# A vision tower with a Mamba block: softplus cubic, skip connection, gate and casts moved between engines

## The chip, the cores and the metric

One Trainium2 chip, all 8 cores. The batch of 64 images is split in eight, and each core runs the same program on 8 images. The metric is the device time in microseconds of the slowest core. Engines: TensorE (PE, with its weight loads PEld), VectorE (DVE), ScalarE (ACT), GpSimd (POOL), and SyncE (SP), which starts the DMAs.

## The reference, cut to what matters

Images become 14 x 14 patches plus one class token, 197 tokens of 128 features. Then come a bidirectional Mamba block with a feed-forward part, a mixture of experts, a Fourier mixing layer and layer norms, with residuals. The change lies in the Mamba block, which runs once forward and once backward (d = 0, 1) over 256 inner channels and 16 states:

```
xc = silu(conv(x) + conv_b)
dbc = xc @ xproj.T                       # 8 ranks, 16 of B, 16 of C
dt = softplus(dbc[:, :8] @ dt_w.T + dt_b)
per token:  h = exp(dt * A) * h + (dt * xc) * B ;  y = sum over states of h * C
y = (y + xc * Dp) * silu(z)              # skip connection, then the gate
return y @ out_w.T
```

Softplus is computed as max(x, 0) + log(1 + exp(-|x|)). With u = exp(-|x|), the logarithm is one ScalarE logarithm of the part of u above a small edge, plus a polynomial without a constant term in v = min(u, edge).

## The kernel before, in words

A core holds four groups (G = 4) of two images, 394 token columns (T); the 256 channels are two halves of 128 partitions, so a full tile is 128 x 788. Features lie on partitions, tokens along the row.

The program is a row of blocks: `tokens` (patches to tokens, and the preparation of the first scan unit), `layers` (the scan, and then the experts), `mix` and `finish`. In `layers` a unit is one direction of one group, (n, d), eight units in the order (0,0), (0,1), (1,0) and so on. A unit has 16 steps k, one state each. The text calls units with d = 0 forward and with d = 1 backward.

Each engine has its own program in the order it is written, and engines meet at semaphores. In step k of a unit:

- GpSimd multiplies `dtx` by the state's row of B (`drive`, L1578), up to four states ahead (RING = 4), into `db`.
- ScalarE computes the decays exp(dt * A), two halves per state, mostly into PSUM (`decay_half`, L1412). PSUM has room for three halves, so a decay waits for an earlier scan. The decays of states 8 and 9, and of 1 and 2 in later backward units, go to SBUF instead.
- VectorE runs the scan (L1671) into `hst`, then the read-out (L1682), which multiplies the state before it by C and writes `hc`.
- TensorE broadcasts the C row of a state over the partitions (`spread_c`, L1258) into one PSUM bank, and adds up the states by multiplying `hc` by the identity (`add`, L1267) into `y_ps`. An fp32 product is two hardware instructions, so the two halves are four.

While a unit scans, the next one is prepared in the same steps: TensorE's convolution (`conv`, steps 2 and 4), ScalarE's copy of it (`copy_conv`, L342, steps 3 and 5) between two decays, SiLU with two table loads at step 6, the projection (`project_pe`, step 7), at step 8 the casts of B and C (`project_dve`, L428, L433) and ScalarE's copy of the ranks (L375), at steps 9 to 11 the exponential and logarithm of softplus (`project_act`), at steps 11 to 13 its polynomial on VectorE (L437 to L454), and at steps 13 and 14 GpSimd's part (`project_pool`): the low part of the split B and C (L412), `dtx` = dt * xc (L417) and a reset of the first column. `dt` and `dtx` must be there before the next unit's first drive and decays.

Between the steps stand the parts that finish earlier units: the skip connection on VectorE at step 2 of the following unit (`skip`, L1691, two instructions, reading `y_ps`), the gate on GpSimd at step 5 (`gate`, L1584), the output product on TensorE at step 10 (L1288), norms on ScalarE at steps 11 and 12 and on GpSimd at step 13 (L1593, L1605), and for groups 1 to 3 the feed-forward part at the start of backward units (L1304 to L1315 on TensorE, gelu on ScalarE, L1484). `y_ps` is one accumulator, so the first sum of a unit waits until the skip has read it.

After the last unit VectorE runs the last skip, GpSimd splits the second expert weight (`split_w2_pool`, L987) and then runs the last gate, and the last output product stands between the expert chunks (0, 3) and (0, 4) on TensorE. Each expert chunk goes from TensorE to ScalarE (gelu, L1062), VectorE (weights, L1110 to L1118), ScalarE and GpSimd (splits, L1077 and L1083) and back to TensorE.

Of the kernel before, what the change touches and what calls it, by code (L numbers as in the profile page):

```python
# [15 lines left out]
P = 128  # L16
D = 128
# [27 lines left out]
EDGE = 1.0 / 31.0  # L45
# [142 lines left out]
def scan_front(ctx, nc, S):  # L188
# [3 lines left out]
    def sb(name, shape, dt=F32):  # L192
# [176 lines left out]
    def project_act(act, n, d, k):  # L369

        if k == 8:
# [4 lines left out]
                .then_inc(s.dtr.sem, 1)  # L376
        elif k == 9:
# [13 lines left out]
        elif k == 12:  # L391
# [3 lines left out]
            nc.scalar.activation(bc[32:64, d], res1[32:64], ACT.Copy).then_inc(s.second.sem, 1)  # L395

# [25 lines left out]
    def project_dve(dve, n, d, k):  # L422

        step = lambda i: s.poly.at(n, 5 * d + i)
        if k == 8:
            dve.wait_ge(s.xp.sem, s.xp.at(n, d + 1))
            dve.wait_ge(s.cb.sem, s.cb.at(n - 1, NS * (d + 1)))
            nc.vector.tensor_copy(bc[:, d], M.A[0:96, 0:T]).then_inc(s.bc1.sem, 1)  # L428
# [6 lines left out]
        elif k == 11:  # L435
            dve.wait_ge(s.softplus.sem, s.softplus.at(n, 4 * d + 2))
            nc.vector.tensor_scalar(v[:], dtx[:, d], EDGE, None, ALU.min).then_inc(s.poly.sem, 1)  # L437
            dve.wait_ge(s.poly.sem, step(1))
            dve.wait_ge(s.softplus.sem, s.softplus.at(n, 4 * d + 3))
            nc.vector.scalar_tensor_tensor(out=dtx[:, d], in0=v[:], scalar=-4.0 / 3.0, in1=v[:],  # L440
                                           op0=ALU.add, op1=ALU.mult).then_inc(s.poly.sem, 1)
        elif k == 12:
            dve.wait_ge(s.poly.sem, step(2))
            nc.vector.scalar_tensor_tensor(out=dtx[:, d], in0=dtx[:, d], scalar=2.0, in1=v[:],
                                           op0=ALU.add, op1=ALU.mult).then_inc(s.poly.sem, 1)
            dve.wait_ge(s.poly.sem, step(3))
            nc.vector.scalar_tensor_tensor(out=dtx[:, d], in0=dtx[:, d], scalar=-4.0, in1=v[:],
                                           op0=ALU.add, op1=ALU.mult).then_inc(s.poly.sem, 1)
        elif k == 13:
# [3 lines left out]
            dve.wait_ge(s.poly.sem, step(5))  # L453
            nc.vector.scalar_tensor_tensor(out=dt[:, d], in0=dtx[:, d], scalar=-0.25, in1=mag[:],  # L454
# [8 lines left out]
def tokens(nc, S, I, M):  # L463
# [3 lines left out]
    with ExitStack() as ctx:  # L467
# [160 lines left out]
        def _(act):  # L628
# [9 lines left out]
            def step(n, i, p, live):  # L638
# [9 lines left out]
                for c in range(CH):  # L648
# [1578 lines left out]
```

## Time and profile before

| | us |
|---|---|
| median of 3 runs | 714.28 (713.84 to 715.53) |
| the profiled execution | 714.1 |
| span of its slowest core (core 2) | 712.3 |
| spans of the eight cores | 706.5 to 712.3 |
| VectorE busy | 608.9 (85%) |
| TensorE busy | 539.9 (76%) |
| ScalarE busy | 407.2 (57%) |
| GpSimd busy | 377.6 (53%) |

The profiled execution took 1.8 us more than the span of its slowest core. Busy shares are means over stages with different limits: the first scan of `layers` starts at 103.30, the last read-out of the last unit at 548.06, and the experts follow. A row of the order of time has the start, the duration, the engine, the line, the operation, output and inputs, a count (several like instructions in a row are merged), and in brackets how long the engine had been idle before it and which instruction released it. Where an instruction's duration is longer than that of its like, it waited for something while it was already counted as busy.

### The profile page before, as it was taken

The numbers are of one execution on the slowest core, as the hardware profiler recorded it, in microseconds if no ns is written. First come the engines' busy times: TensorE is split into PE (matmuls) and PEld (weight loads), VectorE is DVE, ScalarE is ACT, GpSimd is POOL, SyncE is SP. The second block draws the span as 40 slices with busy tenths as digits, with TensorE's granted clock in tenths as the row PEclk, the third lists the DMA queues.
The fourth block names the chain that finished last, engine by engine and source line by source line (L and its number), as shares of the span: only waits on it lengthen the run. The fifth ranks groups of instructions, "written<-read, shape, count | busy, mean of one in ns | idle before, by whom it ended". The sixth has DMA issues, their size and how long they took to land. (4 is left out here: it accounts for less than half of the span.)

```text
span 712.3 us, 7428 instructions; the slowest of 8 cores (706.5 to 712.3 us)
## 1 busy us (share of the span) xinstructions
PE 539.9 (76%) x2149; PEld 345.8 (49%) x2149; DVE 608.9 (85%) x844; ACT 407.2 (57%) x720; POOL 377.6 (53%) x271
## 2 busy tenths in 40 slices
PE   4858946758858859878859868859677888979846
PEld 4847723325325426435425434424334667868644
DVE  6999459999999998999997999999987677989812
ACT  4224645735746756755756765756723576765713
POOL 2634246468378388668469649648523434333101
PEclk9889988989989999979999999988979998999987
DMA  8610351410510510310410140230000940000031
GB/s 245 210 47 1 96 154 54 124 59 1 135 47 1 138 46 1 137 46 2 122 60 1 52 133 0 80 118 0 0 1 0 299 173 2 0 1 1 1 90 46
DMA packets 13415, 48.55 MB, mean 68 GB/s; under 512 B 1638, under 2 KB 5163, under 8 KB 12478
## 3 DMA queue, kind: packets, MB, share of 16 engines
q1 hardware_dynamic: 12238, 47.29, 21.7%
q10 hardware_dynamic: 1136, 0.79, 0.4%
q8 instruction: 17, 0.28, 0.2%
q14 instruction: 24, 0.20, 0.1%
HBM read 46.01 MB, written 2.06 MB: 67 GB/s over the span
## 5 line engine op out<-in xcount | busy, mean ns | idle before, releaser
L1578 POOL TENSOR_TENSOR mb_rings<-scan 128x788 f32<-128x788 f32 x128 | 228.6, 1801 | 74.4 <-DVE mb_rings L1671 68.4
L1267 PE MATMUL mb_ps<-mb_rings,ident 128*128 128x394 f32 x512 | 216.2, 548 | 3.2 <-DVE mb_yd L1691 2.9
L1671 DVE TENSOR_TENSOR_SCAN mb_rings<-mb_ps,mb_rings 128x788 f32<-128x788 f32 x106 | 189.9, 1792 | 12.0 <-ACT mb_ps L1412 11.7
L1412 ACT ACTIVATE mb_ps<-scan,neg_a 128x394 f32<-128x394 f32 x212 | 117.8, 583 | 130.9 <-DVE mb_rings L1671 130.7
L1267 PEld LDWEIGHTS mb_ps<-mb_rings,ident 128*128 128x128 f32 x512 | 105.0, 211 | 55.2 <-issue 18.1
L1258 PE MATMUL mb_ps<-mb_bc,sel 96*128 96x394 bf16 x128 | 46.3, 361 | 109.4 <-DVE mb_rings L1682 106.4
L1682 DVE TENSOR_TENSOR mb_rings<-mb_rings,mb_ps 128x788 f32<-128x788 f32 x128 | 121.5, 949 | 8.0 <-issue 4.5
L1258 PEld LDWEIGHTS mb_ps<-mb_bc,sel 96*128 96x128 bf16 x128 | 12.6, 98 | 173.7 <-DVE mb_rings L1682 163.6
L1083 POOL TENSOR_TENSOR ex_gl<-mb_rings,ex_gh 128x394 fp32r<-128x394 f32 x31 | 35.3, 1139 | 62.5 <-ACT ex_gh L1077 62.5
L1671 DVE TENSOR_TENSOR_SCAN mb_rings<-scan,mb_rings 128x788 f32<-128x788 f32 x22 | 49.5, 2252 | 0.0
L693 POOL TENSOR_TENSOR tk_pl<-tk_pix,tk_ph 128x392 fp32r<-128x392 f32 x24 | 25.2, 1057 | 41.8 <-ACT tk_ph L654 35.5
L1062 ACT ACTIVATE mb_rings<-mb_ps,cols 128x394 f32<-128x394 f32 x64 | 35.6, 585 | 11.1 <-PE mb_ps L1012 10.9
L412 POOL TENSOR_TENSOR mb_bc<-mb_rest,mb_part 32x394 bf16<-32x394 f32 x8 | 7.4, 926 | 55.0 <-ACT mb_part L394 45.8
L1077 ACT ACTIVATE ex_gh<-mb_rings 128x394 fp32r<-128x394 f32 x31 | 16.5, 531 | 28.8 <-DVE mb_rings L1114 28.5
L1110 DVE TENSOR_SCALAR ex_gh<-mb_rings,ew 128x197 fp32r<-128x197 f32 x48 | 24.6, 554 | 8.3 <-ACT mb_rings L1062 8.2
L1010 PE MATMUL mb_ps<-mb_xh,mb_wh 128*128 128x394 f32 x64 | 28.3, 442 | 2.3 <-ACT mb_rings L1062 2.2
L1010 PE MATMUL mb_conv_ps<-ex_gh,mb_wl 128*128 128x394 f32 x64 | 24.1, 377 | 7.7 <-DVE ex_gl L1118 6.1
L654 ACT ACTIVATE tk_ph<-tk_pix 128x392 fp32r<-128x392 f32 x24 | 12.2, 527 | 29.3 <-PE tk_tok_ps L570 28.7
L417 POOL TENSOR_TENSOR scan<-scan,mb_xc 128x788 f32<-128x788 f32 x8 | 14.8, 1846 | 24.0 <-DVE scan L454 24.0
L1412 ACT ACTIVATE scan<-scan,neg_a 128x394 f32<-128x394 f32 x44 | 25.3, 612 | 0.0
L2037 POOL TENSOR_TENSOR fi_res<-fi_res,h 128x394 f32<-128x394 f32 x3 | 3.1, 1022 | 40.2 <-DVE fi_res L2047 40.2
L1011 PE MATMUL mb_ps<-mb_xl,mb_wh 128*128 128x394 f32 x64 | 22.7, 354 | 0.0
(305 smaller groups left out, 1171.4 us busy)
## 6 DMA issues: line engine op xcount, KB each, us to landing
scan<-b_rows SPq DMA_DIRECT2D x32, 788.0 KB, 6.7
scan<-in_modes_w SPq DMA_DIRECT2D x4, 2048.0 KB
tk_pix<-in_pixels SPq DMA_DIRECT2D x4, 1176.0 KB, 9.4
mw<-in_moe_w SPq DMA_DIRECT2D x2, 1024.0 KB
scan<-in_tok_w SPq DMA_DIRECT2D x3, 384.0 KB, 6.3
mw<-in_taps SPq DMA_DIRECT2D x1, 1024.0 KB
out<-fi_res SPq DMA_DIRECT2D x4, 197.0 KB, 2.7
by_mode<-mx_rows SPq DMA_DIRECT2D x2, 256.0 KB, 2.7
```

What stands on the lines that cost most here:

```text
L693: nc.gpsimd.tensor_tensor(pl[:, c], pix[:, 1 - p, c], ph[:, c], ALU.subtract)\
L1010: nc.tensor.matmul(out, high, rows_h, start=first, stop=False)
L1011: nc.tensor.matmul(out, high, rows_l, start=False, stop=False)
L1062: nc.scalar.activation(g[:, (n * N + c) % HELD], up_ps(u), ACT.Gelu, bias=col(S, "moe_b1", c))\
L1083: nc.gpsimd.tensor_tensor(gl[:, (n * N + c) % HELD], g[:, (n * N + c) % HELD], gh[:, (n * N + c) % HELD], ALU.subtract).then_inc(s.low_p.s ...
L1110: ins = nc.vector.tensor_scalar(of(gh, c, b), of(g, c, b), weight(n, c, b), None, ALU.mult)
L1258: nc.tensor.matmul(c_ps[:, 0:T], S.sel[:, NS + k:NS + k + 1].to_broadcast([96, D]), bc[:, d], start=True, stop=True).then_inc(s.cb.sem, 1)
L1267: mm = nc.tensor.matmul(y_ps[:, half, 0:T], S.ident[:], hc[:, k % RING, half], start=(k == 0), stop=(k == NS - 1))
L1412: return nc.scalar.activation(out, dt[:, d, half], ACT.Exp, scale=S.neg_a[:, d, half, k:k + 1])
L1578: nc.gpsimd.tensor_tensor(db[:, k % RING], dtx[:, d], bs[:, k].unsqueeze(1).to_broadcast([P, 2, T]), ALU.mult).then_inc(s.db.sem, 1)
L1671: nc.vector.tensor_tensor_scan(hst[:, k % RING].rearrange("q h t -> q (h t)"), decays.place(S, (n, d, k)), db[:, k % RING].rearrange("q h ...
L1682: nc.vector.tensor_tensor(hc[:, k % RING], hst[:, k % RING], c_ps[:, 0:T].unsqueeze(1).to_broadcast([P, 2, T]), ALU.mult).then_inc(s.hc.se ...
```

## The change

Five edits.

- Softplus: the quartic of v (four scalar_tensor_tensor, of which the last also adds the rest) becomes a cubic, scale * ((v + shift)^2 + rest) * v. The square is a ScalarE instruction (`square_act`) at step 12, into `dtx`, which then holds the value that VectorE reads at step 13. The edge moves from 1/31 to 1/40. VectorE keeps the minimum at step 11, the addition of max and logarithm at step 12, and two scalar_tensor_tensor at step 13.
- Skip: xc * Dp is no longer computed by VectorE. Four diagonal matrices are made by ScalarE ahead of the first decays, and TensorE starts the accumulation of every unit with two products of a diagonal and xc, ahead of the sum of state 0 and behind the wait for `y_ps`.
- Gate: VectorE multiplies `y_ps` by silu(z) in one 128 x 788 instruction at step 2 of the following unit, where the skip was; GpSimd's gate goes, at step 5 and behind the split of the expert weight.
- B and C: the first cast (L428) moves from VectorE to ScalarE, behind the copy of the ranks; VectorE's subtraction waits for it.
- Semaphores follow: `yd` goes; what waited for it waits for `yz` (the gate) or `ys` (the sums).

```diff
-            nc.vector.tensor_copy(bc[:, d], M.A[0:96, 0:T]).then_inc(s.bc1.sem, 1)
+            act.wait_ge(s.cb.sem, s.cb.at(n - 1, NS * (d + 1)))
+            nc.scalar.activation(bc[:, d], M.A[0:96, 0:T], ACT.Copy).then_inc(s.bc1.sem, 1)
...
+    def square_act(act, n, d):
+        act.wait_ge(s.poly.sem, s.poly.at(n, 3 * d + 1))
+        act.wait_ge(s.softplus.sem, s.softplus.at(n, 4 * d + 3))
+        nc.scalar.activation(dtx[:, d], v[:], ACT.Square, bias=S.log_shift[:]).then_inc(s.square.sem, 1)
...
         elif k == 13:
+            dve.wait_ge(s.square.sem, s.square.at(n, d + 1))
+            nc.vector.scalar_tensor_tensor(out=dtx[:, d], in0=dtx[:, d], scalar=LOG_REST, in1=v[:],
+                                           op0=ALU.add, op1=ALU.mult).then_inc(s.poly.sem, 1)
+            dve.wait_ge(s.poly.sem, s.poly.at(n, 3 * d + 3))
+            nc.vector.scalar_tensor_tensor(out=dt[:, d], in0=dtx[:, d], scalar=LOG_SCALE, in1=mag[:],
                                            op0=ALU.mult, op1=ALU.add).then_inc(s.dt.sem, 1)
...
                 if k == 0:
-                    pe.wait_ge(s.yd.sem, s.yd.at(n, 2 * d))
+                    pe.wait_ge(s.yz.sem, s.yz.at(n, d))
+                    pe.wait_ge(diag_made.sem, 2 * d + 2)
+                    for half in range(2):
+                        nc.tensor.matmul(y_ps[:, half, 0:T], diag[:, 2 * d + half], xc[:, d, half], start=True,
+                                         stop=False)
...
+                    if ahead and k == 12:
+                        M.square_act(act, *following(n, d))
                     if ahead:
                         M.project_act(act, *following(n, d), k)
...
+            for i in range(4):
+                nc.scalar.activation(diag[:, i], S.ident[:], ACT.Copy, scale=col(S, f"skip{i // 2}", i % 2))\
+                    .then_inc(diag_made.sem, 1)
             M.clear_edges(act)
...
-            def skip(n, d):
+            def gate(n, d):
                 dve.wait_ge(s.ys.sem, s.ys.at(n, NS * (d + 1)))
...
+                dve.wait_ge(s.zs.sem, s.zs.at(n, 2 * d + 2))
+                y, z = (x.rearrange("q h (b t) -> q h b t", b=PAIR) for x in (y_ps[:, :, 0:T], zs[:, d]))
+                nc.vector.tensor_tensor(z, y[:, :, :, ::-1] if d else y, z, ALU.mult).then_inc(s.yz.sem, 1)
```

## Rows read from the trace of the kernel before

**Rows 1.** Window, length, busy us (instructions): PE, PEld, DVE, ACT, POOL; clock, DMA.
```profile
213.00:268.00 55.00, 40.91 (x132) 22.29 (x132) 52.34 (x44) 36.19 (x62) 38.19 (x25) 0.97 0.21 60
```

**Rows 2.** VectorE's instructions grouped by line and shape: count, busy us, mean ns.
```profile
L1682 DVE TENSOR_TENSOR mb_rings<-mb_rings,mb_ps 128x788 f32<-128x788 f32 x128 | 121.5, 949 | 8.0 <-issue 4.5 <-PE mb_ps L1258 3.5
...
L447 DVE SCALAR_TENSOR_TENSOR scan<-scan 128x788 f32<-128x788 f32 x8 | 13.2, 1646 | 0.3
...
L451 DVE SCALAR_TENSOR_TENSOR scan<-scan 128x788 f32<-128x788 f32 x8 | 11.0, 1374 | 0.0
L1691 DVE SCALAR_TENSOR_TENSOR mb_yd<-mb_xc,cols,mb_ps 128x394 f32<-128x394 f32 x16 | 9.3, 620 | 2.6 <-PE mb_ps L1267 2.6
...
L440 DVE SCALAR_TENSOR_TENSOR scan<-scan 128x788 f32<-128x788 f32 x8 | 7.8, 979 | 0.7 <-ACT scan L387 0.5
L454 DVE SCALAR_TENSOR_TENSOR scan<-scan 128x788 f32<-128x788 f32 x8 | 7.8, 979 | 0.3
```

**Rows 3.** VectorE in order of time, single rows of several stretches.
```profile
112.86 0.95 DVE L1682 TENSOR_TENSOR mb_rings<-mb_rings,mb_ps 128x788 f32<-128x788 f32 x1
...
234.91 0.55 DVE L428 CAST mb_bc<-mb_conv_ps 96x394 bf16<-96x394 f32 x1
...
245.20 1.79 DVE L1671 TENSOR_TENSOR_SCAN mb_rings<-mb_ps,mb_rings 128x788 f32<-128x788 f32 x1
...
248.78 1.74 DVE L447 SCALAR_TENSOR_TENSOR scan<-scan 128x788 f32<-128x788 f32 x1
...
280.40 1.80 DVE L1671 TENSOR_TENSOR_SCAN mb_rings<-mb_ps,mb_rings 128x788 f32<-128x788 f32 x1 [2.05 <-ACT mb_ps L1412]
...
317.93 1.80 DVE L1671 TENSOR_TENSOR_SCAN mb_rings<-mb_ps,mb_rings 128x788 f32<-128x788 f32 x1
...
552.28 3.81 DVE L1110 TENSOR_SCALAR ex_gh<-mb_rings,ew 128x197 fp32r<-128x197 f32 x2
```

**Rows 4.** GpSimd in order of time, single rows of three stretches.
```profile
248.76 0.93 POOL L412 TENSOR_TENSOR mb_bc<-mb_rest,mb_part 32x394 bf16<-32x394 f32 x1 [6.55 <-ACT mb_part L394]
...
252.42 1.72 POOL L1578 TENSOR_TENSOR mb_rings<-scan 128x788 f32<-128x788 f32 x1
256.06 1.84 POOL L417 TENSOR_TENSOR scan<-scan,mb_xc 128x788 f32<-128x788 f32 x1 [1.93 <-DVE scan L454]
...
316.15 1.71 POOL L1578 TENSOR_TENSOR mb_rings<-scan 128x788 f32<-128x788 f32 x1
...
554.10 1.86 POOL L1584 TENSOR_TENSOR mb_zs<-mb_yd,mb_zs 128x788 f32<-128x788 f32 x1
```

**Rows 5.** ScalarE in order of time, steps 8 and 12 of one unit.
```profile
234.84 0.49 ACT L375 ACTIVATE mb_ranks<-mb_conv_ps 24x394 f32<-24x394 f32 x1
...
248.15 0.53 ACT L394 ACTIVATE mb_part<-mb_rest 32x394 bf16<-32x394 f32 x1
```

**Rows 6.** ScalarE's instructions grouped by line: the logarithm of softplus.
```profile
L387 ACT ACTIVATE scan<-scan,past_edge 128x788 f32<-128x788 f32 x8 | 7.6, 952 | 0.3
```

**Rows 7.** TensorE in order of time: token stage, first unit, two openings, experts.
```profile
89.61 0.93 PE L622 MATMUL tk_var_ps<-scan,mean 128*128 128x394 f32 x2 [0.59 <-ACT scan L660]
...
108.94 2.83 PE L1267 MATMUL mb_ps<-mb_rings,ident 128*128 128x394 f32 x4
111.56 0.54 PE L1258 MATMUL mb_ps<-mb_bc,sel 96*128 96x394 bf16 x1
...
217.57 0.34 PE L1258 MATMUL mb_ps<-mb_bc,sel 96*128 96x394 bf16 x1 [0.98 <-DVE mb_rings L1682]
...
276.94 0.34 PE L1258 MATMUL mb_ps<-mb_bc,sel 96*128 96x394 bf16 x1
277.12 1.49 PE L1267 MATMUL mb_ps<-mb_rings,ident 128*128 128x394 f32 x4
278.45 0.33 PE L1258 MATMUL mb_ps<-mb_bc,sel 96*128 96x394 bf16 x1
...
556.11 2.07 PE L1288 MATMUL mb_ps<-mb_zs,woc 128*128 128x394 f32 x4 [2.82 <-POOL mb_zs L1584]
```

More of the change, by code:

```diff
@@ L44 @@
 EPS = 1e-5
-EDGE = 1.0 / 31.0
+EDGE = 1.0 / 40.0
+LOG_SCALE, LOG_SHIFT, LOG_REST = 0.32417043595703454, -0.7710677386096155, 2.4902512143021154
 RESET = 1e15
@@ L208, in scan_front @@
         xp=2, bc1=2, res1=2, part2=2,
-        second=2, third=2, dtr=2, dtp=4, dx=4, softplus=8, poly=10, dt=2, dtx=2, copied=4, reset=2,
+        second=2, third=2, dtr=2, dtp=4, dx=4, softplus=8, poly=6, square=2, dt=2, dtx=2, copied=4, reset=2,
         db=2 * NS, da_early=1, da_late=1, da_sbuf=1, st=2 * NS, cb=2 * NS, hc=2 * NS, ys=2 * NS,
-        yd=4, yz=2, h2=1, up=4, gl=4, hn=1, sums=1)
+        yz=2, h2=1, up=4, gl=4, hn=1, sums=1)
     b_out = Signal(ctx, nc, "mb_b_out", 2, 16)
@@ L437, in project_dve @@
             nc.vector.tensor_scalar(v[:], dtx[:, d], EDGE, None, ALU.min).then_inc(s.poly.sem, 1)
[L438 to L441, printed above, removed]
         elif k == 12:
[L443 to L449, printed above, removed]
             dve.wait_ge(s.softplus.sem, s.softplus.at(n, 4 * d + 4))
@@ L452, in project_dve @@
                                            op0=ALU.max, op1=ALU.add).then_inc(s.poly.sem, 1)
-            dve.wait_ge(s.poly.sem, step(5))
-            nc.vector.scalar_tensor_tensor(out=dt[:, d], in0=dtx[:, d], scalar=-0.25, in1=mag[:],
+        elif k == 13:
+            dve.wait_ge(s.square.sem, s.square.at(n, d + 1))
[3 more added lines that the diff above has]
+            nc.vector.scalar_tensor_tensor(out=dt[:, d], in0=dtx[:, d], scalar=LOG_SCALE, in1=mag[:],
                                            op0=ALU.mult, op1=ALU.add).then_inc(s.dt.sem, 1)
@@ L459, in scan_front @@
     M.project_act, M.project_pool, M.project_dve = project_act, project_pool, project_dve
+    M.square_act = square_act
     return M
@@ L1625, in unit @@
                         norm(LN_X, n - 2)
-                    elif k == 5 and (n, d) != units[0]:
-                        gate(*preceding(n, d))
                     elif k == 8 and d == 1 and n:
@@ L1650, in _ @@
             E.split_w2_pool(pool)
-            gate(G - 1, 1)
             late = {"norm_b": LN_B, "norm_ff": LN_FF, "norm_x": LN_X}
@@ L1683, in read_out @@
                                         c_ps[:, 0:T].unsqueeze(1).to_broadcast([P, 2, T]), ALU.mult).then_inc(s.hc.sem, 1)
-            def skip(n, d):
+            def gate(n, d):
                 dve.wait_ge(s.ys.sem, s.ys.at(n, NS * (d + 1)))
-                dve.wait_ge(s.yz.sem, s.yz.at(n, d))
-                for half in range(2):
-                    out = images(yd[:, half])
-                    nc.vector.scalar_tensor_tensor(out=out[:, :, ::-1] if d else out, in0=images(xc[:, d, half]),
-                                                   scalar=col(S, f"skip{d}", half),
-                                                   in1=images(y_ps[:, half, 0:T]),
-                                                   op0=ALU.mult, op1=ALU.add).then_inc(s.yd.sem, 1)
+                dve.wait_ge(s.zs.sem, s.zs.at(n, 2 * d + 2))
+                y, z = (x.rearrange("q h (b t) -> q h b t", b=PAIR) for x in (y_ps[:, :, 0:T], zs[:, d]))
+                nc.vector.tensor_tensor(z, y[:, :, :, ::-1] if d else y, z, ALU.mult).then_inc(s.yz.sem, 1)
             def half_sum(n):
@@ L1719, in unit @@
                     if k == 2 and (n, d) != units[0]:
-                        skip(*preceding(n, d))
+                        gate(*preceding(n, d))
                     scan(n, d, k)
@@ L1740, in _ @@
             read_out(G - 1, 1, NS - 1)
-            skip(G - 1, 1)
+            gate(G - 1, 1)
             token_sums(G - 2)
```

18 lines of the change are left out of this document (8 added, 10 removed).

## The prediction, made before the result was known

> **What bounds the kernel now.** I read the stages first (busy time by window), then the groups of VectorE by line, then the order of time of each engine around one unit. The window of one whole scan unit shows VectorE busy 52.3 of 55 us, against 41 for TensorE, 36 for ScalarE, 38 for GpSimd [rows 1]. So between 103 and 552 us a microsecond taken off VectorE comes off the span, unless another engine has become late meanwhile. Two facts qualify this. First, some VectorE instructions last longer than their work: of five 128x788 scalar_tensor_tensor (stt) per unit three take 0.98 us, the fourth 1.65 and the fifth 1.37 on average [rows 2]. In the order of time the fourth starts at 248.78 and lasts 1.74 us, while GpSimd works from 248.76 to 249.69; 0.83 us after GpSimd's end it ends too [rows 3, 4]: it waited for GpSimd's instruction. Second, VectorE idles at a few places, up to 2.05 us at step 5 of a unit, behind a ScalarE copy that waits for TensorE's convolution [rows 3].
>
> **The change, part by part.** Sums are against the profiled execution, 714.1 us (span 712.3 and 1.8 around it); the median shown, 714.28, is 0.2 above.
>
> *Softplus cubic.* Five stt become three, eight times, seven of them inside the scan. Their five groups hold 13.2, 11.0 and three times 7.8 us (the first and the last of the three stand there), 47.6 in all [rows 2]; three plain ones of 0.98 would be 23.5. Of the difference, 24.1, at least 2.0 belong to the unit that is prepared in the token stage, so the seven others lose at most 22.1 us: 13.7 of removed work (14 x 0.98) and 8.4 of stalls. The square goes to ScalarE, between the decays and the copy at 248.15; with a bias operand it should last about as long as the logarithm of the same size, 0.95 us [rows 5, 6]. So it ends at about 249.1 with the old times, while VectorE, after scan 12 (end 246.99), a read-out, the magnitude stt, scan 13 and a read-out, asks for it 0.9 + 0.9 + 1.7 + 0.9 = about 4.3 us after that end (starts overlap the ends before them by 0.1), at 251.25 [rows 2, 3]. Two microseconds of slack: the new wait is hidden.
>
> But the stalls are not simply gone. The square pushes everything behind it on ScalarE back by 0.86, and with it GpSimd's chain: the low part of bc, the norms, drive 15 (252.42), then dt times x (256.06), which had waited 1.93 us for VectorE [rows 4]. Two of the three remaining stt now ask for their inputs where these run. From no stall to one whole drive, 1.72, in each unit gives 0 to 12.0 us; I take 0.9, what the fourth stt waited, so 6.3. (The Trainium skill, "SBUF — State Buffer", section "Who interferes with whom", says that a VectorE instruction with two SBUF inputs and a GpSimd one that reads SBUF exclude each other for the whole instruction, and the later one blocks. The trace agrees in the 1.74 against 0.98. By that page alone each of the three can block for a drive, 36 us in seven units, an estimate from the same 1.72.)
>
> GpSimd's chain then limits the start of the next unit. In backward units the next unit's first drive ends at 317.86, and the scan that uses it starts at 317.93 [rows 3, 4]. So from the last stt on, GpSimd has no slack there, and what its drive 15 ends later than that stt is lost. Today it is 1.93 early; the square takes 0.86 of that, the earlier stt about 1.0, and if GpSimd itself waits 0.85 for a stt, it is 0.8 late. Three units do so, two of them more, since ScalarE already waits for TensorE's output product at step 11. Forward units have slack before the next scan and a gelu wait after it that hides the rest. I take 3 us, bounds 0 and 5.
>
> *Cast of B and C to ScalarE.* VectorE's 0.55 us (0.59 from start to start) goes, but its next instruction waits for ScalarE. There the copy of the ranks starts at 234.84, VectorE's cast at 234.91 [rows 3, 5]: the two are level. The new copy follows 0.39 later and takes about 0.5, so the subtraction starts 0.92 instead of 0.59 after the old cast's start: 0.33 lost in the five units like this one, 1.7 us. In the other two the scan behind it stalls for GpSimd anyway, at no cost. Bounds: 4.1 gained (7 x 0.59, if ScalarE is early) and 2.3 lost.
>
> *Skip and gate.* Two stt of 0.62, 1.07 from start to start, become one product of a PSUM and an SBUF operand, 788 wide; the read-out has that form and takes 0.95 [rows 2], so 0.2 less. TensorE gets four more fp32 instructions per unit; a group of four lasts 1.49 us, and the broadcast behind it starts 1.33 after it (277.12 to 278.45) [rows 7]. In regular openings (of the forward units and the first backward one) the broadcast behind the sums of state 0 waits 0.98 for VectorE, at 217.57 [rows 7]. That hides 1.0 of the 1.33, the shorter gate most of the rest: zero. In the openings of backward units of groups 1 and 2 TensorE does not pause from the down products to the broadcast at 276.94, and VectorE's scan already waits 2.05 us at the end of that chain [rows 3, 7]. There the 1.33 is exposed, twice. The last unit has no convolution and hides it. With 0.2 back: 2.5 us lost; bounds 0, and 9.3 (7 x 1.33). GpSimd's gate leaves GpSimd, which was waiting soon after; no VectorE work with two SBUF inputs stood beside it, so nothing inside the loop.
>
> *Start.* In the token stage the square sits ahead of the ScalarE square for which TensorE waits 0.59 [rows 7]: 0.85 lost. The four diagonals on ScalarE come ahead of the first decays; the copy of the ranks, three times as wide, takes 0.49 [rows 5], so I take 0.2 each, 0.8. In the first unit four of TensorE's instructions take 2.83 us instead of 1.49 [rows 7], so the four new ones add about 2.6 ahead of the broadcast at 111.56, which the read-out needs at 112.86 [rows 3, 7]: 1.3 stays. Together 2.9; bounds 0.8 and 4.
>
> *End of the scan.* GpSimd's last gate starts only at 554.10, behind its split of expert weights. TensorE waits 2.82 us for it, to 556.11, and the expert chunks behind stand still; VectorE's first weighting, started at 552.28, lasts 3.81 us, to 556.1 [rows 3, 4, 7]. With the gate on VectorE at once, GpSimd is free at 554.1 and TensorE never stops. That is 1.9 for VectorE and up to 3.9 for the chunk behind the product; I take 3.2, bounds 0 and 4.
>
> Sum: 22.1 - 6.3 - 3.0 - 1.7 - 2.5 - 2.9 + 3.2 = 8.9, so 714.1 - 8.9 = 705.2, and 705.4 for the median.
>
> **The rivals.**
>
> *The whole VectorE saving arrives.* The stt slip between GpSimd's instructions, and its chain keeps up: without the 6.3 and the 3.0 the gain is 18.2, giving 695.9 + 0.2 = 696.1. For it: the first of the three moves to step 12, ahead of GpSimd's first op there. Against: the fifth stt, at step 13, stalled too, 1.37 on average [rows 2].
>
> *GpSimd's chain takes the gain.* If every unit loses 1.15 us at its end rather than three of them one, the 3.0 is 8, and with a tail worth 2 the gain is 2.7: 711.4 + 0.2 = 711.6. For it: no slack in backward units. Against: forward units have some.
>
> *Slower by port stalls.* Place: the two stt of step 13. Mechanism: each finds a GpSimd drive just started and waits 1.72, so 24.1 us instead of 6.3: 8.9 slower than the profiled 714.1, 723.2 for the median. It decides from 2.2 us of stall per unit, and shows as slower from 2.5. For it: drive 15 and the norms move into just that place. Against: no stt in the rows waited over 1 us, and two drives seldom stand back to back there. (By the rule of the Trainium skill above, this happens only where GpSimd issues first both times.)
>
> *The change does not do what it says.* ScalarE, not VectorE, would set steps 8 and 13: if the square came 3 us late instead of 2 early, seven units lose 21 more and nothing is gained. The order of time speaks against it by two microseconds.
>
> **How the numbers follow.** The forecast, 701 to 709: 0.55. The whole saving, 696 to 701: 0.18. GpSimd's chain, 709 to 714: 0.15, a third of it within 0.3%. Port stalls: 0.06. Late square: 0.06, half of it within 0.3%, a third faster, the rest slower. The range 698 to 712 leaves out the better half of the second case and the tails. A measurement of this kernel can tell about 0.3%, 2.1 us, from no change. Within it I put 0.08: 0.05 from the GpSimd chain, 0.03 from the late square. Slower 0.07, faster 0.85.
>
> **What would show it.** Right: two stt fewer per unit; the square ending before VectorE asks; one stt of step 13 at about 1.9 us; scan 5 of the backward units waiting about 3.4 us for ScalarE instead of 2.05; the subtraction of step 8 waiting about 0.9 for ScalarE; TensorE's output product of the last unit at 553 less the gain so far, with no wait on GpSimd. The forecast is wrong if the stt of step 13 all stand at 0.98 and no scan at step 0 waits for GpSimd (too slow a forecast), or if both stand near 2.7 or VectorE waits for the square (too fast).

## The result, and the profile after

The changed kernel takes 707.81 us (median of 4 runs, 707.48 to 708.72) against 714.89 for the kernel before beside it: ratio 0.9907, 95% interval 0.9894 to 0.9921, a gain of 7.1 us. A second measurement, beside later runs, gave 0.9914 (0.9892 to 0.9936). The forecast was 705.4, 8.9 faster.

In many of the runs below, pairs of neighbouring cores stood at a granted clock of 0.88 to 0.90, where the others had 0.91 to 0.94, and were some 5 to 10 us longer, so that beside each median stand numbers over cores above 0.905 alone. Those are the median span of such cores over all runs of a kernel, and, in one profiled execution each, the mean start of the first scan, the mean loop (from there to the start of the last skip or gate) and the mean tail (from there to VectorE's last end), over the two to eight such cores that it has.

| kernel | median of its runs | ratio to before (95%) | median core span | first scan | loop | tail |
|---|---|---|---|---|---|---|
| before | 714.3 to 714.9 | 1 | 710.5 | 104.3 | 446.5 | 155.6 |
| changed | 707.81 | 0.9907 (0.9894 to 0.9921) | 704.5 | 106.4 | 441.2 | 152.7 |
| changed, again | 708.24 | 0.9914 (0.9892 to 0.9936) | 704.4 | 106.0 | 440.5 | 153.1 |
| softplus part alone | 708.22 | 0.9881 (0.9844 to 0.9918) | 700.1 | 105.3 | 436.4 | 156.6 |
| skip and gate part alone | 718.27 | 1.0043 (1.0014 to 1.0072) | 714.3 | 105.5 | 451.7 | 155.1 |
| changed, cast back on VectorE | 705.51 | 0.9881 (0.9859 to 0.9903) | 701.9 | 106.5 | 438.1 | 153.0 |
| changed, no diagonal products | 709.46 | 0.9915 (0.9887 to 0.9943) | 700.5 | 106.5 | 436.6 | 152.8 |
| changed, products at step 14 | 710.15 | 0.9956 (0.9925 to 0.9986) | 706.2 | 105.9 | 439.8 | 155.9 |
| changed, square at step 11 | 715.24 | 0.9978 (0.9945 to 1.0011) | 706.4 | 106.2 | 444.1 | 153.1 |
| changed, drive 15 early | 711.41 | 0.9937 (0.9909 to 0.9965) | 705.0 | 106.5 | 442.0 | 152.5 |
| changed, drive 15 behind the min | 709.41 | 0.9898 (0.9852 to 0.9945) | 698.4 | 106.1 | 433.5 | 153.8 |
| the last, cast back | 703.07 | 0.9823 (0.9799 to 0.9847) | 696.9 | 106.4 | 432.9 | 153.6 |
| softplus part and drive 15 behind the min | 697.19 | 0.9773 (0.9745 to 0.9801) | 692.4 | 105.0 | 428.0 | 155.2 |
| drive 15 behind the min, cast back, three edits more | 708.10 | 0.9891 (0.9867 to 0.9916) | 700.8 | 105.2 | 437.3 | 153.9 |

The experiments are compared by core span and loop. The medians do not tell all of them apart: the softplus part alone, the cast on VectorE, the run without products and the first two with drive 15 moved have ratios whose intervals overlap the changed kernel's. The runs come from more than one chip; beside them the kernel before had a core span of 710.4 to 710.7 each time.

Of the change, the loop gained 5.3 to 6.0 us, the tail 2.5 to 2.9, and the start lost 1.7 to 2.1. The two slowest cores alone would mislead: core 2 before has by chance the longest tail of its eight (158.1), so its trace beside core 3 after reads as 4.4 us from the loop and 6 from the tail.

VectorE's groups after (slowest core; line, operation, tiles, count, busy us and mean ns, idle ahead of them and its releasers), the answer to [rows 2]:

```profile
L1675 DVE TENSOR_TENSOR_SCAN mb_rings<-mb_ps,mb_rings 128x788 f32<-128x788 f32 x106 | 189.7, 1790 | 20.4 <-ACT mb_ps L1419 10.8 <-POOL mb_rings L1590 9.3
...
L452 DVE SCALAR_TENSOR_TENSOR scan<-scan 128x788 f32<-128x788 f32 x8 | 11.6, 1455 | 0.3
...
L449 DVE SCALAR_TENSOR_TENSOR scan<-scan 128x788 f32<-128x788 f32 x8 | 8.7, 1091 | 0.0
...
L1694 DVE TENSOR_TENSOR mb_zs<-mb_ps,mb_zs 128x788 f32<-128x788 f32 x8 | 7.8, 974 | 3.8 <-PE mb_ps L1274 3.8
L445 DVE SCALAR_TENSOR_TENSOR scan<-scan 128x788 f32<-128x788 f32 x8 | 7.8, 970 | 1.2 <-ACT scan L393 1.2
...
L438 DVE TENSOR_TENSOR mb_rest<-mb_conv_ps,mb_bc 96x394 f32<-96x394 f32 x8 | 4.5, 565 | 7.2 <-ACT mb_bc L379 7.2
```

The five stt groups of [rows 2] are three, 28.1 us instead of 47.6. In return two waits are new: 9.3 us of scans waiting for GpSimd's drive, and 7.2 of the subtraction waiting for ScalarE's cast. Of the first, 7.3 us a core stand at scan 0, in six units; the rest is step 5, which waited as long for ScalarE before (8.0 in all, now 8.1), and where the two end together. In the mean over cores VectorE's busy time in the loop fell by 20.6 us and its idle time rose by 15.3.

The end of a forward unit after, the one of [rows 3 to 5] at 245 to 258: VectorE, then GpSimd, then ScalarE in order of time.

```profile
247.29 1.79 DVE L1675 TENSOR_TENSOR_SCAN mb_rings<-mb_ps,mb_rings 128x788 f32<-128x788 f32 x1
...
253.33 0.97 DVE L449 SCALAR_TENSOR_TENSOR scan<-scan 128x788 f32<-128x788 f32 x1
254.34 1.55 DVE L452 SCALAR_TENSOR_TENSOR scan<-scan 128x788 f32<-128x788 f32 x1
...
262.03 1.80 DVE L1675 TENSOR_TENSOR_SCAN mb_rings<-mb_ps,mb_rings 128x788 f32<-128x788 f32 x1 [1.00 <-POOL mb_rings L1590]
```

```profile
252.18 0.92 POOL L421 TENSOR_TENSOR mb_bc<-mb_rest,mb_part 32x394 bf16<-32x394 f32 x1 [6.87 <-ACT mb_part L397]
253.98 1.06 POOL L1600 TENSOR_TENSOR mb_cg<-mb_cg,mb_sq 128x394 f32<-128x394 f32 x1 [0.88 <-ACT mb_sq L1478]
255.17 1.45 POOL L1612 TENSOR_TENSOR mb_h<-mb_cg 128x394 f32<-128x394 f32 x1
256.58 1.71 POOL L1590 TENSOR_TENSOR mb_rings<-scan 128x788 f32<-128x788 f32 x1
258.25 1.85 POOL L426 TENSOR_TENSOR scan<-scan,mb_xc 128x788 f32<-128x788 f32 x1
260.17 0.10 POOL L428 MEMSET scan<- 128x4 f32 x1
260.28 1.71 POOL L1590 TENSOR_TENSOR mb_rings<-scan 128x788 f32<-128x788 f32 x1
```

```profile
250.61 0.94 ACT L404 ACTIVATE scan<-scan,log_shift 128x788 f32<-128x788 f32 x1
251.57 0.53 ACT L397 ACTIVATE mb_part<-mb_rest 32x394 bf16<-32x394 f32 x1
```

Counted from the scan of step 12 (245.20 before, 247.29 after), ScalarE's copy starts at +4.28 instead of +2.95, drive 15 at +9.29 instead of +7.22, and the last stt ends at +8.60. Before, dt times x waited 1.93 us for it and began at +10.86. Now dt is ready 2.26 earlier, and GpSimd, which had been 1.93 us early, is 2.36 late (255.89 to 258.25). Scan 0 of the next unit starts as the first drive ends. The square itself ends at 251.55, 1.8 us before VectorE asks. Of the 2.07 us by which drive 15 comes later, 1.33 are the copy's. The rest is GpSimd's own: its two norm instructions ahead of the drive last 1.06 and 1.45 us beside VectorE's two stt, and before they took 0.89 each:

```profile
250.56 0.89 POOL L1593 TENSOR_TENSOR mb_cg<-mb_cg,mb_sq 128x394 f32<-128x394 f32 x1 [0.87 <-ACT mb_sq L1471]
251.57 0.89 POOL L1605 TENSOR_TENSOR mb_h<-mb_cg 128x394 f32<-128x394 f32 x1
```

### The profile page after: what moved, and what is told of

It is laid out like the page before. It is cut to its first block and busy times, and to the rows that moved or that the text cites. A ratio compares the mean times of both kernels' runs of the same rounds, so it can differ in the third digit from the quotient of the medians.

```text
span 705.6 us, 7457 instructions; the slowest of 8 cores (702.7 to 705.6 us)
## 1 busy us (share of the span) xinstructions
PE 545.8 (77%) x2181; PEld 351.2 (50%) x2181; DVE 584.7 (83%) x813; ACT 419.1 (59%) x740; POOL 370.1 (52%) x263
## 5 line engine op out<-in xcount | busy, mean ns | idle before, releaser
L1274 PE MATMUL mb_ps<-mb_rings,ident 128*128 128x394 f32 x512 | 211.1, 537 | 1.3 <-DVE mb_rings L1686 1.3
L1675 DVE TENSOR_TENSOR_SCAN mb_rings<-mb_ps,mb_rings 128x788 f32<-128x788 f32 x106 | 189.7, 1790 | 20.4 <-ACT mb_ps L1419 10.8
L1419 ACT ACTIVATE mb_ps<-scan,neg_a 128x394 f32<-128x394 f32 x212 | 118.0, 583 | 116.4 <-DVE mb_rings L1675 106.0
L1675 DVE TENSOR_TENSOR_SCAN mb_rings<-scan,mb_rings 128x788 f32<-128x788 f32 x22 | 50.6, 2299 | 0.0
L653 ACT ACTIVATE tk_ph<-tk_pix 128x392 fp32r<-128x392 f32 x24 | 12.2, 528 | 29.7 <-PE tk_tok_ps L569 29.3
L1111 DVE TENSOR_SCALAR ex_gh<-mb_rings,ew 128x197 fp32r<-128x197 f32 x48 | 21.6, 491 | 7.0 <-ACT mb_rings L1063 6.8
L1419 ACT ACTIVATE scan<-scan,neg_a 128x394 f32<-128x394 f32 x44 | 25.2, 611 | 0.0
L1600 POOL TENSOR_TENSOR mb_cg<-mb_cg,mb_sq 128x394 f32<-128x394 f32 x12 | 14.1, 1171 | 18.8 <-ACT mb_sq L1478 17.5
L1012 PE MATMUL mb_conv_ps<-ex_gl,mb_wl 128*128 128x394 f32 x64 | 22.6, 353 | 0.0
```

Source lines behind the costliest of these rows:

```text
L1012: nc.tensor.matmul(out, high, rows_l, start=False, stop=False)
L1111: ins = nc.vector.tensor_scalar(of(gh, c, b), of(g, c, b), weight(n, c, b), None, ALU.mult)
L1274: mm = nc.tensor.matmul(y_ps[:, half, 0:T], S.ident[:], hc[:, k % RING, half], start=False, stop=(k == NS - 1))
L1419: return nc.scalar.activation(out, dt[:, d, half], ACT.Exp, scale=S.neg_a[:, d, half, k:k + 1])
L1675: nc.vector.tensor_tensor_scan(hst[:, k % RING].rearrange("q h t -> q (h t)"), decays.place(S, (n, d, k)), db[:, k % RING].rearrange("q h ...
```

## The experiments

Edits are to the changed kernel where nothing else is said.

**The softplus part alone, on the kernel before.** The diff is the part of the change from `EDGE` to `square_act` and the three stt; cast, skip and gate stay as before.

> The kernel before with the softplus part alone (square on ScalarE, three stt instead of five); cast, skip and gate as before. Theory A (the square and the earlier stt leave GpSimd's chain - low part of bc, norm, drive 15, dt times x, first drive - late, and scan 0 of the next unit pays for it): the stt groups shrink by about 17.7 us over the loop, 7 to 9 us come back as VectorE waiting for GpSimd's drive at scan 0, 0.9 goes at the start: 8 to 10 us faster than before, about 705 to 707. Rival B (the saving arrives, and what ate it are the cast and the diagonal products): no scan waits for a drive, 15 to 17 us faster, 698 to 700.

Measured: core span 700.1 against 710.5, 10.4 less, and the loop 10.1 less. The waits are those of the whole change (core 2, what VectorE waited for: total us, times, longest):

```profile
DVE mb_rings L1675 <- ACT mb_ps L1414: 11.0, 8, 2.3
...
DVE mb_rings L1675 <- POOL mb_rings L1582: 7.3, 6, 1.4
```

At scan 0 it is 7.3 us, as in the whole change. Theory A holds, with a gain just above its 8 to 10: GpSimd's lateness comes with this part, by itself. But 700.1 is also less than the whole change's 704.4, so by core span the other two parts cost (the medians, 708.22 and 707.81, do not show it).

**The skip and gate part alone, on the kernel before.** Diagonals, `add`, `gate` and the semaphores; five stt and VectorE's cast as before.

> The kernel before with the skip and gate part alone (diagonal products on TensorE, gate as one VectorE product read from PSUM); five stt and VectorE's cast as before. Theory A: 1.3 us saved on VectorE, about 3 us in the tail because TensorE no longer stands for GpSimd's last gate, against about 1.5 at the start (diagonals, first products) and 1.5 to 3 at the openings and the last unit's routing: within 2 us of the kernel before, no wait of scan 0 for a drive. Rival B (the diagonal products are what ate the gain): 4 to 6 us slower than before.

Measured: 3.8 us slower by core span, 3.4 by median; rival B is nearer. The loop is 5.2 longer, the start 1.2 later. VectorE's read-outs wait 5.3 us longer than before (12.2 a core instead of 6.9); here as in the other kernels nearly every such wait ends 0.09 us after TensorE's broadcast of C, so it is for TensorE, also where the profile names no releaser. The tail gained only 0.5; on six of its eight cores GpSimd's split of expert weights began 0.9 to 1.4 us before the last gate, not 2.76 as in the changed kernel, and these six have the longer tails (154.1 to 156.4, against 153.4 and 153.6).

**Drive 15 early.** GpSimd idles 6.87 us ahead of the low part of bc; the drive is put there (the wait of that instruction moves with it, from 15 drives to 16).

```
+                    if k == 13:
+                        drive(n, d, 15)        # and no longer at k == 14
```

> The changed kernel with GpSimd's drive 15 issued ahead of the low part of bc (its inputs and its buffer are there by then, GpSimd idles 6.9 us in that place), so that dt times x follows the norms at once. Theory A: the waits of scan 0 for a drive (8.8 us a core in the loop) go; some of it comes back as a wait for ScalarE's decays, which step 5 already shows: 5 to 8 us faster than the changed kernel, 700 to 703. Rival B (another chain stands right behind GpSimd's, so that its lateness costs nothing): under 2 us faster, 706 or more.

Measured: core span 705.0 against 704.4. That is rival B's number, but not for its reason. The waits of scan 0 (7.3 us; the 8.8 of the expectation have step 5 in them) are gone. But VectorE's min of step 11 rose from 3.9 to 10.5 us in the loop. Its group, and one instance with GpSimd's drive beside it (core 0):

```profile
L442 DVE TENSOR_SCALAR scan<-scan 128x788 f32<-128x788 f32 x8 | 11.1, 1388 | 5.5 <-ACT scan L388 5.5
```
```profile
247.16 1.50 DVE L442 TENSOR_SCALAR scan<-scan 128x788 f32<-128x788 f32 x1
```
```profile
246.51 1.72 POOL L1590 TENSOR_TENSOR mb_rings<-scan 128x788 f32<-128x788 f32 x1 [0.86 <-DVE mb_rings L1677]
```

The drive ends at 248.23, the min at 248.66, 0.43 later; alone it takes 0.56. It waited for GpSimd, although it has one SBUF input only. (The Trainium skill, "SBUF — State Buffer", section "Who interferes with whom", counts `tensor_scalar` in a 2-port mode among the instructions that contend; the trace agrees, with 1.50 against 0.56.) So what GpSimd's chain won was paid at the port, 6.6 us at the min. (Two more sums moved, and nearly cancel: scans last 4.4 us less and read-outs wait 5.7 longer; the run behind the min has both again.) That left open whether a place without a price exists.

**The square one step earlier.** ScalarE runs it behind the relu of step 11 instead of behind the decays of step 12.

```
-                    if ahead and k == 12:
+                    if ahead and k == 11:      # behind project_act
                         M.square_act(act, *following(n, d))
```

> The changed kernel with the square issued one step earlier on ScalarE, behind the relu of step 11, where ScalarE idles about 0.6 us, instead of behind the decays of step 12. Theory A1 (the square's 0.94 us ahead of the copies is what makes GpSimd's chain late): the copies and the chain come about 0.6 us earlier, 7 or 8 waits of scan 0 shrink by that: 3 to 4.5 us faster than the changed kernel. Theory A2 (the chain is late mostly because the stt behind scan 12 and 13 are gone and dt is ready sooner, and the chain stands on the output product and its norm): under 1.5 us.

Measured: core span 706.4, 2.0 slower, outside both. Again the waits of scan 0 shrank (7.3 to 0.6 us) and the price went to the port: GpSimd's instructions now run where VectorE's two stt of step 13 stand (core 0):

```profile
L452 DVE SCALAR_TENSOR_TENSOR scan<-scan 128x788 f32<-128x788 f32 x8 | 13.7, 1713 | 0.3
...
L449 DVE SCALAR_TENSOR_TENSOR scan<-scan 128x788 f32<-128x788 f32 x8 | 12.2, 1529 | 0.0
```

They hold 25.9 us against 20.3 in the changed kernel. The read-outs wait 4.4 us longer for TensorE too, as they do in the other runs in which scan 0 no longer waits. The means of this run are of two cores.

**Drive 15 behind the min.** As the run with the drive early, but the drive waits until the min is done.

```
+                    if k == 13:
+                        if ahead:
+                            a, e = following(n, d)
+                            pool.wait_ge(M.s.poly.sem, M.s.poly.at(a, 3 * e + 1))
+                        drive(n, d, 15)
```

> The changed kernel with drive 15 ahead of the low part of bc, as in the run before, but behind VectorE's min of step 11, so that it runs beside a scan and a read-out that have a PSUM operand. Theory E (the earlier drive won 6.0 us at scan 0 and lost 6.6 on the min, which lasted 1.5 us instead of 0.56 because GpSimd held the port; beside a scan it costs nothing): the min back at 0.56, scan 0 waits under 3 us in all, 4 to 6 us faster than the changed kernel. Rival F (another chain is right behind, the freed time comes up as a wait elsewhere): under 1.5 us.

Measured: core span 698.4, 6.0 less, and the loop 7 to 7.7 less: theory E. The groups and the places (slowest core):

```profile
L449 DVE SCALAR_TENSOR_TENSOR scan<-scan 128x788 f32<-128x788 f32 x8 | 7.8, 970 | 0.0
...
L442 DVE TENSOR_SCALAR scan<-scan 128x788 f32<-128x788 f32 x8 | 4.5, 560 | 5.5 <-ACT scan L388 5.5
```
```profile
243.74 1.71 POOL L1590 TENSOR_TENSOR mb_rings<-scan 128x788 f32<-128x788 f32 x1 [2.14 <-DVE scan L442]
...
254.90 1.84 POOL L426 TENSOR_TENSOR scan<-scan,mb_xc 128x788 f32<-128x788 f32 x1
...
256.92 1.72 POOL L1590 TENSOR_TENSOR mb_rings<-scan 128x788 f32<-128x788 f32 x1
```

The min is back at 0.56, and the drive runs beside a scan that reads PSUM, at no price. The first drive of the next unit ends at 258.64, before VectorE is there, and no scan 0 waits for GpSimd. Against the run with the drive early, 6.6 of the loop's 8.5 us are the min. Against the changed kernel two sums moved beside the 7.3 us at scan 0. The scans' own time fell by 4.3 us in the mean, all of it in the scans whose decays lie in SBUF, while those with decays in PSUM kept theirs. And the read-outs wait 5.3 us longer for TensorE's broadcasts. The changed kernel, then this run (core 3 of each):

```profile
L1686 DVE TENSOR_TENSOR mb_rings<-mb_rings,mb_ps 128x788 f32<-128x788 f32 x128 | 121.4, 949 | 6.6 <-issue 3.6 <-PE mb_ps L1261 1.5 <-DVE mb_rings L1675 1.3
L1675 DVE TENSOR_TENSOR_SCAN mb_rings<-scan,mb_rings 128x788 f32<-128x788 f32 x22 | 50.6, 2299 | 0.0
```
```profile
L1680 DVE TENSOR_TENSOR_SCAN mb_rings<-mb_ps,mb_rings 128x788 f32<-128x788 f32 x106 | 189.8, 1791 | 13.8 <-ACT mb_ps L1419 11.1 <-POOL mb_rings L1590 2.0 <-DVE mb_rings L1691 0.3
L1691 DVE TENSOR_TENSOR mb_rings<-mb_rings,mb_ps 128x788 f32<-128x788 f32 x128 | 121.7, 950 | 15.1 <-issue 9.1 <-DVE mb_rings L1680 3.7 <-PE mb_ps L1261 2.1
L1680 DVE TENSOR_TENSOR_SCAN mb_rings<-scan,mb_rings 128x788 f32<-128x788 f32 x22 | 47.3, 2148 | 0.0
```

So GpSimd's late drives stalled scans of the openings too, and a part of VectorE's wait at scan 0 had covered a wait for TensorE.

**The cast back on VectorE.** The copy of `M.A` into `bc` and its waits return to `project_dve`, step 8.

> The changed kernel with the cast of B and C on VectorE again. Theory G (the cast's 3.9 us on VectorE are dearer as 7.2 us of waits for ScalarE, and ScalarE's own chain gets 0.5 us a unit back): 1.5 to 3.5 us faster than the changed kernel. Rival H (the wait only takes the place of later ones at steps 9 and 0, so the place of the cast is worth nothing either way): within 1 us.

Measured: core span 701.9, 2.5 less; ratio 0.9881 against 0.9914: theory G. VectorE casts for 3.9 us more, and the 7.2 us of waits for ScalarE's cast are gone. In five units scan 9 follows scan 8 by 4.59 us instead of 4.97. In the other two, the backward units of groups 1 and 2, the cast's place is worth nothing: the subtraction's wait of 1.30 and 1.44 us is gone, but VectorE casts for 0.6 and scan 9, whose decays lie in SBUF, lasts 0.7 longer. From scan 8 to scan 10 it is 7.97 us in the one and 7.83 in the other, in both kernels. The changed kernel, then this run (core 3 of each, the first of the two units; scan 8 started at 290.05 and 287.57):

```profile
294.56 0.56 DVE L438 TENSOR_TENSOR mb_rest<-mb_conv_ps,mb_bc 96x394 f32<-96x394 f32 x1 [1.30 <-ACT mb_bc L379]
295.05 2.19 DVE L1675 TENSOR_TENSOR_SCAN mb_rings<-scan,mb_rings 128x788 f32<-128x788 f32 x1
...
298.02 1.79 DVE L1675 TENSOR_TENSOR_SCAN mb_rings<-mb_ps,mb_rings 128x788 f32<-128x788 f32 x1
```
```profile
291.83 2.92 DVE L1676 TENSOR_TENSOR_SCAN mb_rings<-scan,mb_rings 128x788 f32<-128x788 f32 x1
...
295.54 1.78 DVE L1676 TENSOR_TENSOR_SCAN mb_rings<-mb_ps,mb_rings 128x788 f32<-128x788 f32 x1
```

Five times 0.38 is 1.9. A further 1.0 us stands in the first unit, where scan 1 now follows scan 0 by 2.62 us instead of 3.01, and scan 4 follows scan 3 by 4.67 instead of 5.24 to 5.34.

**The products at step 14.** TensorE issues the four products of a diagonal at step 14 into the running sum.

```
+                    if k == 14:
+                        skip(n, d)             # diag_made, then the products, start=False
```

> The changed kernel with the four diagonal products of a unit issued at its step 14, where TensorE waits 0.9 to 3.5 us for VectorE, instead of ahead of state 0's sums. Theory C (the products at the opening put off the broadcasts behind them in every unit, and the routing in the last one): 3 to 5 us off the loop, 703 to 705, the last unit about 1.5 shorter and the waits of VectorE for TensorE's broadcast or routing about 2.5 less. Rival D (what the skip part cost comes from VectorE's gate in place of GpSimd's and the new order, not from the products' place): under 1 us.

Measured: core span 706.2, 1.8 slower: neither. The loop still gained 0.7 to 1.4 us; the tail lost 2.7 to 3.1. In the last unit GpSimd's split began 0.92 us before the last gate on every core instead of 2.76, which goes with a longer tail in the skip and gate run too. In the loop the wait moved: the read-outs of states 2 and 3 wait 2.3 us less for TensorE, those of state 15 2.4 more. There the products are dear, and the rows show the clock. TensorE's products of the changed kernel, then those of this run (core 2), then this run's windows with the granted clock behind the busy times:

```profile
L1270 PE MATMUL mb_ps<-mb_xc,mb_diag 128*128 128x394 f32 x32 | 13.6, 551 | 2.2 <-DVE mb_zs L1694 2.2
```
```profile
L1278 PE MATMUL mb_ps<-mb_xc,mb_diag 128*128 128x394 f32 x32 | 18.7, 726 | 0.0
```
```profile
260.00:263.00 3.00, 2.97 (x6) 1.69 (x7) 2.55 (x2) 1.18 (x3) 2.93 (x3) 0.50 0.74 233
263.00:266.00 3.00, 3.00 (x7) 1.48 (x6) 1.82 (x2) 2.98 (x6) 3.00 (x3) 0.58 0.10 38
266.00:270.00 4.00, 3.90 (x12) 1.90 (x11) 3.52 (x2) 2.40 (x4) 4.00 (x3) 1.00 0.00 0
```

In step 14 TensorE had idled 3.37 us, the granted clock was 0.50 (1.2 GHz), and four products took 2.76 us instead of 1.49. On this core six of the eight groups of four took 2.05 to 2.83 us, in the changed kernel one. The gap that looked free costs up to twice per product. So this run says nothing against theory C.

**No diagonal products.** As the changed kernel, without them: TensorE leaves the skip term out of y, and ScalarE still makes the diagonals.

> The changed kernel without the diagonal products: the skip term is left out of y, all else as in the changed kernel. Theory C (the products at the openings cost what the prediction took for them or more): first unit 1 to 1.5 us shorter, two backward units 0.6 to 1.3 each, the routing of the last unit 1.3: 3 to 5 us faster than the changed kernel, 703 to 705. Rival D (their place hardly matters, as the run with them at step 14 says, because GpSimd's drive at scan 0 and ScalarE's decays end the same waits a little later): under 1.5 us.

Measured: core span 700.5, 3.9 less; loop 436.6 against 440.5 to 441.2: theory C. Of this, 1.8 to 2.0 us are the last unit, and 0.6 to 1.0 each the first one and the backward ones of groups 1 and 2. Its read-out ahead of scan 5 of a backward unit (core 2), and the changed kernel's (core 3):

```profile
277.08 0.97 DVE L1682 TENSOR_TENSOR mb_rings<-mb_rings,mb_ps 128x788 f32<-128x788 f32 x1 [0.55 <-PE mb_ps L1261]
280.10 1.80 DVE L1671 TENSOR_TENSOR_SCAN mb_rings<-mb_ps,mb_rings 128x788 f32<-128x788 f32 x1 [2.05 <-ACT mb_ps L1415]
```
```profile
279.13 0.97 DVE L1686 TENSOR_TENSOR mb_rings<-mb_rings,mb_ps 128x788 f32<-128x788 f32 x1 [1.14 <-PE mb_ps L1261]
...
282.15 1.80 DVE L1675 TENSOR_TENSOR_SCAN mb_rings<-mb_ps,mb_rings 128x788 f32<-128x788 f32 x1 [2.05 <-ACT mb_ps L1419]
```

**Both repairs.** Drive 15 behind the min, and the cast on VectorE.

> The changed kernel with both repairs: drive 15 behind VectorE's min of step 11 and ahead of the low part of bc, and the cast on VectorE. If the two gains add (7.3 and 2.7 us in the loop, from the runs of each alone): about 698 us, 10 less than the changed kernel. If they meet in the same waits: 700 to 701.

Measured: core span 696.9, 7.5 less than the changed kernel, loop 432.9: 1.5 of the cast's 2.5 us arrive in the span, and only 0.5 of its 2.4 to 3.1 in the loop. The subtraction's 7.2 us of waits are gone here too. But the scans' own time rises by 2.5 us over the run behind the min, where the cast alone added 1.1 to 1.3, and the read-outs wait as long as there (11.3), where the cast alone took about 1.0 off them.

**The softplus part and drive 15 behind the min, on the kernel before.** Neither cast nor skip nor gate.

> The kernel before with the softplus part alone and drive 15 behind VectorE's min: neither the cast nor the skip and gate part. If the drive's new place wins about 7 us here too: loop 429 to 430 us, and the tail stays at about 156.6 with TensorE waiting for GpSimd's gate: 698 to 699, level with the run beside it that has the skip and gate part too, so that this part is worth its tail gain and no more. If the skip and gate part were a gain in the loop, this run would be 2 us or more slower than that one.

Measured: 697.19 us, ratio 0.9773 (0.9745 to 0.9801), the best of all kernels here; core span 692.4, 4.5 less than the run above. So the skip and gate part is no gain: it costs 4.9 us in the loop, as much as the read-outs wait longer for TensorE with it (11.3 us instead of 6.4), and 1.4 at the start, and returns 1.6 in the tail.

**Three edits more, on the run with both repairs.**

```
-            norm(LN_X, G - 2)
             E.split_w2_pool(pool)
+            norm(LN_X, G - 2)
...
+                    elif (n, c) == (1, 4):
                         M.square_act(act, 0, 0)   # was at (1, 3), ahead of TensorE's square
```

and the two backward diagonals made in step 13 of the first unit.

> As the run with both repairs, with three more edits off the loop: the token stage's softplus square behind ScalarE's square for TensorE (0.85 us), the two diagonals of the backward direction made in step 13 of the first unit rather than ahead of it (0.4 to 0.5), and GpSimd's split of expert weights ahead of its last norm, so that the split no longer waits for it (up to 2.5 us of the tail). If each pays: 3 to 4 us under that run, about 694 to 695. If another chain ends the token stage and the tail: within 1 us of it.

Measured: core span 700.8, 3.9 slower than without them, where 3 to 4 faster was expected. The two edits of the start pay 1.2 us (first scan 105.2 against 106.4), but from the gate of the unit before to the last gate it takes 64.8 us instead of 60.1. VectorE, then GpSimd there (core 2):

```profile
533.14 1.79 DVE L970 TENSOR_SCALAR eb<-ew,cols 128x4 f32<-128x4 f32 x1
534.97 3.87 DVE L972 SCALAR_TENSOR_TENSOR eb<-ew,cols,eb 128x4 f32<-128x4 f32 x5
```
```profile
532.55 4.66 POOL L990 TENSOR_TENSOR mw_low<-mw,mb_wl 128x1024 fp32r<-128x1024 f32 x2
```

The split, run earlier, stands beside VectorE's expert weights of 128 x 4, and these few elements wait for its two halves: 1.79 us where the changed kernel has 0.22, 3.87 where it has 1.81.

**The changed kernel again**, the yardstick for the runs with it:

> The changed kernel once more, as the yardstick for the runs beside it: 707 to 709 us, a ratio of 0.989 to 0.992 to the kernel before. If the ratio is above 0.994, the gain shown first belongs to that measurement and not to the change.

Measured: 708.24 us, ratio 0.9914, as expected.

## Why the prediction was right or wrong

The total came within 2.4 us, and that is in part luck: a term that failed was offset in part by others that were better. The gain is 7.1 us by the medians and 6.0 by core span, against 8.9. By the prediction's own steps, in means over cores:

- *Softplus cubic, 22.1 less 6.3 of stalls.* The loop's stt fell by 17.7 us (42.9 to 25.2); the sum had 15.8. 21 stt at 0.97 are 20.4, so 4.8 of stalls stay. One of the two of step 13 stalls, as predicted, at 1.54 to 1.69 and not 1.9 (in the first unit it is the other one, 1.95). The square was never late.
- *GpSimd's chain, 3.0, bounds 0 to 5: this step failed.* The waits of scan 0 for the drive are 7.3 us, beyond the bound. The mechanism was the one described, but it was sized too small in three places. It was given to the ends of three backward units, of 1.0 each, and struck those with 1.37 to 1.47 and three forward ones with 1.00, which were held to have slack. And the earlier stt were taken for 1.0 us, when dt came 2.26 sooner behind scan 12, and the square for 0.86, when the copy came 1.33 later; GpSimd's own wait, 0.85 in the sum, was 0.73. So GpSimd was 2.36 late instead of 0.8. Undoing it by the place of drive 15 gave 7.0 to 7.7 us of loop back. That this is near 7.3 is chance: 4.3 more came back in scans with decays in SBUF, a stall that the sum didn't have, and the read-outs took 5.3 for TensorE, which the wait at scan 0 had covered. The rival in which the chain takes the gain had this price right (8.0 against 7.3), but not the total, because the stt and the tail gave more than it assumed.
- *The stalls and the chain are one thing.* The sum had them as two independent terms. Drive 15 early and the square at step 11 show that GpSimd's microseconds move from the scan's wait to the port: 7.3 and 6.6 off the one, 6.6 and 5.6 onto the min and the stt. The rival of port stalls, which needs both stt of step 13 to stall, is nearly what the square at step 11 built: means of 1.53 and 1.71.
- *Cast, 1.7 lost.* 2.5 by the run that undoes it. The wait is the predicted 0.9 in five units, which lose 0.38 each, 1.9 in all. The two units held to be covered were: the subtraction waits 1.30 to 1.45 there, and no time is lost by scan 10. What the sum left out is 1.0 us more at scans 1 and 4 of the first unit.
- *Skip and gate, 2.5 lost.* The gate gave 1.3 (8.1 to 6.8), where the sum had 0.2 and set the rest against the products, and the products cost 3.9 to 4.6 in the loop, against 1.33 exposed twice in the openings and 1.3 in the first unit, 4.0. So the sizes held and the places didn't: scan 5 kept its 2.05 instead of 3.4, the read-out ahead of it grows from 0.55 to 1.14, and the last unit, held to be covered, pays most: its routing waits 0.7 to 2.0 us for TensorE, and the gate 1.5 to 1.6 on the cores with the shorter wait, where without the products they wait 0.6 and 0.3.
- *Start, 2.9 lost, of it 1.3 in the first unit.* The first scan came 1.7 to 2.1 later, against 1.65; the first unit without the products is 0.6 to 0.7 shorter, not 1.3.
- *Tail, 3.2 gained.* 2.5 to 2.9. TensorE's last product starts 2.30 us after the gate on every core, without a wait for GpSimd, where it came 3.94 after the skip on seven cores of the kernel before. There it waited 1.4 us for GpSimd; the 2.82 of the sum stand on core 2 alone:

```profile
550.48 0.98 DVE L1694 TENSOR_TENSOR mb_zs<-mb_ps,mb_zs 128x788 f32<-128x788 f32 x1 [1.68 <-PE mb_ps L1274]
...
551.98 0.81 DVE L1111 TENSOR_SCALAR ex_gh<-mb_rings,ew 128x197 fp32r<-128x197 f32 x2
```
```profile
552.78 1.49 PE L1295 MATMUL mb_ps<-mb_zs,woc 128*128 128x394 f32 x4
```

The first weighting, 3.81 us in [rows 3], takes 0.81.

The parts don't add, since waits overlap. The skip and gate part costs 5.2 us of loop on the kernel before and 4.9 on the softplus part with drive 15 behind the min. In neither does a scan 0 wait for GpSimd, and the read-outs wait 5.3 and 4.9 us longer for TensorE. On the softplus part as it stands, where six scans 0 wait, it costs 1.7 (438.1 with the cast on VectorE against 436.4), and the read-outs wait 1.5 longer. In the three runs in which the waits of scan 0 go, the read-outs wait 4.4 to 5.8 us longer. So GpSimd's late drive and TensorE's late broadcasts are in part paid at the same time.

Two things stay open. Why the repairs of the drive and the cast don't add was seen only in the scans' stalls and the waits, not tested. And no run tells why the cast on ScalarE makes scans 1 and 4 of the first unit late.

## What to carry to other kernels

Where an engine's work is shortened, the engine that feeds its next stage gets a deadline earlier by the same time: follow that chain to its last row and subtract from its slack both the work added ahead of it and the work taken away behind it. In this kernel a GpSimd product had a price beside VectorE's min, its two-input stt and its scans with decays in SBUF, and none beside a scan with decays in PSUM; so look for a place beside instructions with a PSUM operand, and pin it there with a wait. A change of several parts is best timed part by part: here one part was worth more than the whole, by core span alone and, with the drive's new place, by the median too. And a wait that is removed can have covered another: read what rises as well as what falls.

## What the runs showed of the hardware

- VectorE's min of one SBUF input (0.56 us alone) waited for a GpSimd product of two SBUF inputs and took 1.50, and an instruction on 128 x 4 took 1.79 instead of 0.22 beside a GpSimd split of two times 2.3 us: in both the length of the stall goes by the other engine's instruction, not by the size of one's own.
- Where an operand lies decided whether a scan stalled: with drive 15 moved, 22 scans with decays in SBUF went from 50.6 to 47.3 us (core 3), and 106 with decays in PSUM stayed at 189.7 and 189.8.
- The wait goes both ways: beside VectorE's two stt GpSimd's norm instructions took 1.06 and 1.45 us, where they took 0.89 in the kernel before.
- A place where TensorE waits is not free for TensorE's work: behind 3.37 us of idling the granted clock was 0.50, and products that take 1.49 us at full clock took 2.76.
